# Who makes the low parts of the attention rows: GpSimd or VectorE

## The diff under test

The function `ao_low` moves from GpSimd's program to VectorE's, with the same operands, shape, waits and increments. VectorE makes the first two low parts before its loop, behind the low part of the router weights, and then one between the statistics and the norm of a tile (`slots` of an earlier tile comes after it), and one between `h3_low` and `route_experts`. GpSimd keeps the root and the scatters.

```diff
--- before.py
+++ after.py
@@ -1600,12 +1600,6 @@
 
     @block.gpsimd
     def _(pool):
-        def ao_low(q):
-            tt, hf = q // 2, q % 2
-            pool.wait_ge(a_hi, q + 1)
-            pool.tensor_tensor(AS[q][1], A[tt % 2][:, hf * hh:(hf + 1) * hh, :], f32(AS[q][0]),
-                               ALU.subtract).then_inc(a_lo, 1)
-
         def root(tt):
             pool.wait_ge(ln3, 3 * tt + 3)
             pool.tensor_tensor(rstd[tt % 2][:], var[tt % 2][:], eps_pow[:], ALU.pow).then_inc(rstd3, 1)
@@ -1628,21 +1622,12 @@
             pool.dma_start(raw[(e + 1) % 2], t["w_exp"][e + 1]).then_inc(pool_in[e % 2], 16)
 
         pool.sem_inc(a_lo, 1)
-        ao_low(1)
-        ao_low(2)
         pool.wait_ge(fill_in, 16 * NBLK // NT)
         for tt in range(NT):
             root(tt)
-            if 2 * tt + 3 < 2 * NT:
-                ao_low(2 * tt + 3)
             if tt >= 2:
-                scatter(tt - 2, 0)
-                scatter(tt - 2, 1)
-            if 2 * tt + 4 < 2 * NT:
-                ao_low(2 * tt + 4)
-            if tt >= 2:
-                scatter(tt - 2, 2)
-                scatter(tt - 2, 3)
+                for k in range(TOPK):
+                    scatter(tt - 2, k)
         for tt in range(NT - 2, NT):
             for k in range(TOPK):
                 scatter(tt, k)
@@ -1892,6 +1877,12 @@
             else:
                 dve.tensor_copy(pos_si[:], pos_s[:]).then_inc(sorted_made, 1)
 
+        def ao_low(q):
+            tt, hf = q // 2, q % 2
+            dve.wait_ge(a_hi, q + 1)
+            dve.tensor_tensor(AS[q][1], A[tt % 2][:, hf * hh:(hf + 1) * hh, :], f32(AS[q][0]),
+                              ALU.subtract).then_inc(a_lo, 1)
+
         def product(m):
             dve.wait_ge(silu_made, m + 1)
             wait(dve, hid_lo, m - 1)
@@ -1907,12 +1898,17 @@
         dve.sem_inc(y_landed, 1)
         dve.wait_ge(gate_hi, 1)
         dve.tensor_tensor(gate.lo[:], gate_f[:], f32(gate.hi[:]), ALU.subtract).then_inc(gate_lo, 1)
+        dve.wait_ge(a_lo, 1)
+        ao_low(1)
+        ao_low(2)
         for j in range(2):
             dve.wait_ge(keep["ao_out"][j], 16 * NGRP // 2)
         free(dve.memset(seen[0][:], 0.0))
         dve.wait_ge(con_in, 64)
         for tt in range(NT):
             x2_stats(tt)
+            if tt < NT - 1:
+                ao_low(2 * tt + 3)
             if tt >= 2:
                 slots(tt - 2)
             norm(tt)
@@ -1921,6 +1917,8 @@
             if tt >= 1:
                 route_groups(tt - 1)
             h3_low(tt)
+            if tt < NT - 2:
+                ao_low(2 * tt + 4)
             if tt >= 1:
                 route_experts(tt - 1)
             if tt == 1:
```

## What the kernel has to compute

```python
def _L0_attn_ref(hidden_states, w_qkv, w_o):
    ...
    out = jnp.einsum('bhqk,bkhd->bqhd', attn, v).reshape(b, s, HQ * D)
    return jnp.einsum('bso,ho->bsh', out, w_o)          # HQ * D = 2048 -> 512
...
x = x + _L0_attn_ref(_layernorm(x, axis=-1), L0_attn_w_qkv, L0_attn_w_o)
x = x + _L0_ffn_ref(_layernorm(x, axis=-1), ...)        # 16 experts, 4 chosen per token, and a shared one
```

## Where the time went without the edit

| what | value |
|---|---|
| median of three runs | 1463.95 us (1459.25 to 1467.0) |
| the profiled execution's own time, and its span | 1467.53 us, 1465.5 us |
| busy share of the span: TensorE, VectorE, ScalarE, GpSimd | 92%, 55%, 50%, 39% |
| low part of a half tile on GpSimd (L1606), 128x1024 | 15 times, 2.34 to 2.52 us each |
| start of VectorE's addition of tiles 0 to 7 (L1783) | 1044.40, 1057.39, 1074.47, 1089.20, 1103.24, 1117.27, 1131.31, 1144.52 us |
| the seven intervals between them | 12.99, 17.08, 14.73, 14.04, 14.03, 14.04, 13.21 us |

### One profiled run, no edit

One profiled execution on the slowest core, in us unless ns is written; L12 is line 12 of the kernel. 1 busy time (PEld: TensorE's weight loads), 2 busy tenths in 40 slices (PEclk: granted clock), 3 DMA queues, 4 the chain that ended last, 5 costly groups with the idle time before them and its releaser, 6 DMA issues. The chain is left out here.

```text
span 1465.5 us, 22812 instructions
## 1 busy us (share of the span) xinstructions
PE 1347.0 (92%) x7136; PEld 1104.2 (75%) x7136; DVE 802.9 (55%) x1372; ACT 728.0 (50%) x1736; POOL 574.7 (39%) x351
## 2 busy tenths in 40 slices
PE   5999799999999999999987999997989889999991
PEld 4777577878787878887866888886778768787770
DVE  4444465666666666666654444445399843432245
ACT  2444465565556565655544777777311213333330
POOL 2430323232332324141103333335356486328975
PEclk9998799999999999999998999999899999999996
DMA  5786432231414151513042334432543256545767
GB/s 211 255 270 199 158 130 80 101 122 65 164 50 179 43 186 43 186 43 115 1 175 72 101 109 137 136 108 101 225 158 115 87 205 206 179 129 209 251 197 221
DMA packets 78984, 209.66 MB, mean 143 GB/s; under 512 B 5888, under 2 KB 39168, under 8 KB 72960
## 3 DMA queue, kind: packets, MB, share of 16 engines
q1 hardware_dynamic: 69472, 163.65, 32.5%
q0 software_dynamic: 7136, 38.80, 8.0%
q10 hardware_dynamic: 2304, 6.29, 1.1%
HBM read 154.46 MB, written 92.01 MB: 168 GB/s over the span
## 5 line engine op out<-in xcount | busy, mean ns | idle before, releaser
L787 DVE TENSOR_TENSOR probsT_lo<-psTr,probsT_hi 128x512 fp32r<-128x512 f32 x256 | 176.7, 690 | 166.0 <-ACT probsT_hi L740 165.9
L740 ACT CAST probsT_hi<-psTr 128x512 fp32r<-128x512 f32 x256 | 150.0, 586 | 197.5 <-PE psTr L874 193.7
L874 PE MATMUL psTr<-ident,probs 128*128 128x128 f32 x1024 | 153.6, 274 | 12.0 <-DVE probsT_lo L787 5.9
L874 PEld LDWEIGHTS psTr<-ident,probs 128*128 128x128 f32 x1024 | 124.2, 141 | 51.4 <-DVE probsT_lo L787 14.6
L782 DVE TENSOR_REDUCE nmax<-psS 128x1 f32<-128x1024 f32 x128 | 155.4, 1215 | 13.3 <-DMA qe<-stage 7.0
L652 POOL TENSOR_TENSOR w_slots<-ctx_f,w_slots 128x512 fp32r<-128x512 f32 x32 | 41.3, 1290 | 279.3 <-ACT w_slots L703 279.3
L696 ACT ACTIVATE probs<-psS,nmax 128x1024 f32<-128x1024 f32 x128 | 143.6, 1122 | 14.4 <-DVE nmax L782 14.4
L79 PE MATMUL psS<-w_slots 128*128 128x512 f32 x256 | 113.3, 443 | 6.5 <-ACT probs L696 4.6
L79 PE MATMUL psV<-probsT_hi,w_slots 128*128 128x512 f32 x256 | 114.8, 448 | 0.6
L79 PE MATMUL bank<-w_slots,ao_first_hi 128*128 (+1 forms) x244 | 102.8, 421 | 7.1 <-POOL w_slots L1624 4.0
L1624 POOL TENSOR_TENSOR w_slots<-w_ahead,w_slots 128x3072 fp32r<-128x3072 f32 x15 | 102.5, 6836 | 1.2
(11 more groups left out here) (300 smaller groups left out, 3306.4 us busy)
## 6 DMA issues: line engine op xcount, KB each, us to landing
w_ahead<-w_exp POOLq DMA_DIRECT2D x14, 1536.0 KB, 7.7
qe<-stage SPq DMA_DIRECT2D x16, 1024.0 KB, 6.8
w_slots<-qe SPq DMA_DIRECT2D x15, 1024.0 KB, 4.9
wraw<-w_pairs SPq DMA_DIRECT2D x8, 1792.0 KB, 9.5
early<-xs SPq DMA_DIRECT2D x47, 256.0 KB, 3.0
xs<-h_rows SPq DMA_DIRECT2D x47, 256.0 KB
early<-ctx SPq DMA_DIRECT2D x16, 512.0 KB, 9.5
ao<-attn_out SPq DMA_DIRECT2D x32, 256.0 KB, 3.0
```

The source lines that it names most:

```text
L740: act.copy(PT[k % PTN].hi[:], psT[slot][:]).then_inc(turned_hi, 1)
L787: dve.tensor_tensor(out, psT[slot][:], f32(hi), ALU.subtract).then_inc(turned_free, 1)
L874: last = pe.transpose(psT[slot][:, q * P:(q + 1) * P], src(q), ident[:])
```

## A guess before measuring

TensorE, at 13.1 us a tile, was to become the bound instead of VectorE. Gains of 1.1 us (tile 2), 2.6 (tile 3), 0.9 each (tiles 4 to 6) and 0.1 (tile 7), given as 6.6 us, meant 1457.5 us, range 1452.5 to 1462.5.

## Timing with the edit

About level: a run takes 0.37% less time than it did.

| what | before | after |
|---|---|---|
| median of 20 runs each | 1465.18 us (1459.25 to 1469.6) | 1459.18 us (1456.05 to 1462.31) |
| ratio, after to before | | 0.9963, 95% interval 0.9952 to 0.9974 |
| profiled execution, span | 1465.5 us | 1458.7 us |
| VectorE's additions of tiles 0 to 7 | 1044.40 to 1144.52 us | 1044.67, 1057.33, 1073.07, 1087.13, 1100.32, 1113.49, 1126.66, 1139.83 us |
| the seven intervals | 12.99, 17.08, 14.73, 14.04, 14.03, 14.04, 13.21: 100.12 us | 12.66, 15.74, 14.06, 13.19, 13.17, 13.17, 13.17: 95.16 us |

The kernel is 0.37% faster, 0.0037 x 1465 = 5.4 us (3.8 to 7.0 by the interval). In the profiled executions the stage is 100.12 - 95.16 = 4.96 us shorter.

A forecast was written before the change was run, and what follows sets the result against it.

The forecast's parts named there:

- The main cause: Tiles 3 to 6: each GpSimd low part holds VectorE up by about 2 us, some 4.1 us a tile.
- VectorE paces tiles 3 to 6, and TensorE takes over at 13.1 us: Stage: VectorE's tile falls from 14.04 to about 12.2 us, under TensorE's 13.1 us, so TensorE becomes the bound.
- the feared case: Stage: VectorE's queue waits, TensorE stalls each tile at half clock; 9 us longer, 1473 us; slower by over 0.5%: chance 0.06.
- The norm: In a tile: ends about 4.5 us after the addition instead of 5.6, before TensorE's first half ends at 5.45 us.
- The price of a subtraction on VectorE: In each tile: one added subtraction of 128x1024 costs about 1.12 us, two cost 2.24 us.
- The terms of the sum: Stage gains: tile 2 1.1 us, tile 3 2.6 us, tiles 4 to 6 0.9 us each, tile 7 0.1 us.
- The term that failed: tile 3: Tile 3 gains 2.6 us by a shorter wait for the transpose and less time at half clock behind it.
- The stage's gain is passed on to the end: Behind the stage: all that follows starts from its end, so the 6.6 us is passed on.
- The head: Stage start: VectorE makes tile 0's second half behind the router weights, about 1038.4 us, before TensorE wants it at 1038.7 us.

## Review

### Why the prediction was right in its result, and which steps of it failed

The prediction was 1457.5 us, 6.6 us less than before, with 1452.5 to 1462.5 us as the range, and 0.54 for within 0.5%. Measured: 1459.18 us, 5.4 us less by the ratio of 0.9963 (0.9952 to 0.9974). The terms of its sum, as written, add up to 6.5 us, not 6.6. The stage they stand for gained 4.96 us in the profiled executions, so the range of 10 us was wide enough to hide that one of them was 1.9 us too large.

**The main cause.** In the kernel before, GpSimd's subtractions of 128x1024 held up VectorE's operations on SBUF until they ended, and VectorE set the pace of the stage. The cast of 4 columns took 2.41 us beside such a subtraction and 0.17 us without it, the comparison 2.32 and 0.42 us. The change takes 4.14 us of holds a tile from VectorE and adds two subtractions, 2.45 us; VectorE falls below TensorE, and the steady tile goes from 14.04 to 13.17 us. What shows that the holds were the cause: with extra subtractions of 128x1024 on GpSimd, whose result nothing used, put into the changed kernel at the old places, the steady tile took 15.16 us and the kernel 1473.51 us, 0.49% more than before the change, though VectorE's norm waited for GpSimd no longer than without them. Had the gain come from a shorter queue on GpSimd, this kernel would have stayed at 1459 us.

By the trace a held instruction did its work when the one that held it had ended: the cast ended 0.03 us and the comparison 0.29 us behind GpSimd's subtraction, and in the kernel with the extra subtractions one of 1.22 us on VectorE ended 1.08 us behind. With this agrees the Trainium skill, "SBUF — State Buffer", section "Summary: rules for kernel authors": where a VectorE instruction has two SBUF inputs and the GpSimd instruction reads SBUF, "the second one to issue **fully blocks** until the first finishes". The comparison, both of whose inputs lie in SBUF, is such an instruction. The cast has one input; that it is held too is what its 2.41 us against 0.17 us show.

**VectorE paces tiles 3 to 6, and TensorE takes over at 13.1 us.** This was forecast, and it is right: VectorE's tile of 14.04 us was to fall to about 12.2 us, and its work in a tile of 13.19 us was 12.2 us, the rest waits. Three tiles took 13.17 us and one 13.19, and TensorE was busy in all of 52.70 us at its full clock, so the feared case, in which TensorE waits for a low part in each tile and the kernel takes 1473 us, did not come. The norm ended 4.5 us after the addition, as forecast, and TensorE began the transposes 5.64 us after it. With the low parts left out altogether the same tiles took 52.68 us. So of the 1.7 us a tile that VectorE won, only 0.87 us could count. With one of the two low parts moved alone the kernel took 1460.48 us (ratio 0.9966, 0.9951 to 0.9982): the second move buys idle time only.

**The price of a subtraction on VectorE.** Estimated at 1.12 us from 3.36 us for three times the width, measured 1.22 us. It made no difference, as VectorE had the room.

**The terms of the sum.** Tile 2 was to gain 1.1 us and gained 1.34; tiles 4 to 6 were to gain 0.9 us each and gained 0.85, 0.86 and 0.87; tile 7 was to gain 0.1 us and gained 0.04. Tile 1 gained 0.33 us that the sum didn't have, as its transpose, too, no longer comes behind a held norm.

**The term that failed: tile 3.** It was to gain 2.6 us, "a shorter wait for the transpose and less time at the half clock behind it". It gained 0.67 us, and all of that came ahead of the transposes: they began 4.86 us after the addition of tile 2 instead of 5.53 us. TensorE's own wait became shorter, from 4.2 to 2.4 us, but 1.1 us of that came because the addition of tile 2 stood earlier against TensorE's matmuls, and that shows in tile 2. From the transposes to the next addition the tile took 9.20 us in both kernels, as the time at the lower clock did not shrink: 3.4 us at a mean granted clock of 0.51 before, 3.5 us at 0.57 after. With the low parts left out and the clock at 1.00 the same stretch took 7.60 us. So 1.6 us of the missing 1.9 us is the lower clock that was to go. Most of the rest is a pause of VectorE between the addition of tile 2 and its statistics, 0.53 us instead of 0.16; four variants of the changed kernel that were run show 0.5 us there too, and its cause is open.

The wait itself comes from the shared expert's low part, 3.36 us of VectorE in one tile, which the change leaves where it was. With that subtraction spread over four tiles, tiles 2 and 3 took 13.34 and 13.35 us instead of 15.74 and 14.06, without the wait and with the granted clock at 1.00. But the length of the wait alone doesn't say whether the lower clock follows. With one of the two low parts moved alone TensorE waited 3.1 us at this place, longer than with both, and its clock stayed at 1.00; tile 3 took 13.37 us. What decides it is open, and as each kernel was profiled once, it can't be said how often the changed kernel pays this.

**The stage's gain is passed on to the end.** Right as far as it can be seen. The stage won 4.96 us and the kernel 5.4 us (3.8 to 7.0). The two profiled executions differ by 6.8 us; of the part behind the stage, 2.1 us, nothing can be put down to the change, as six executions scatter by 4.5 us there.

**The head: the other step that failed.** At the start of the stage VectorE was to have the low part of tile 0's second half ready at about 1038.4 us, just before TensorE wants it at 1038.7 us. It was done at 1038.78 us, and TensorE's next matmul, due at 1037.92 us, began 0.92 us late. The router weights came 0.4 us later in this execution, the subtraction took 0.1 us longer than estimated, and TensorE was ready 0.8 us earlier, as its clock happened to rise 1.6 us sooner than in the profiled execution before. So the change makes TensorE depend at this place on a load, that of the router weights, which it didn't depend on before. How much that costs differs from one execution to the next: the four variants, which all start the stage as the changed kernel does, show TensorE idle for 0.4, 0.2, 0 and 0 us there, against 0.76 us here. The sum had nothing for it.

### What to carry to other kernels

Before moving work between GpSimd and VectorE, look for short VectorE operations that take 2 us beside a GpSimd operation: what such a move is worth is the holds less the added work, and the whole of it only down to the pace of the next engine. Look also for one long operation in one round of a pipeline: where it makes TensorE wait, a lower clock behind the wait can cost again (1.6 us here), and splitting it over the rounds that have room took the wait away here (15.74 and 14.06 us became 13.34 and 13.35 us in the stage; what the whole kernel gained by it was too small to tell). Don't count on the lower clock to shrink with the wait. Where an engine is freed below the pace of the next one, stop: the second half of this change brought nothing that could be measured.

### What the runs showed of the hardware that had not been expected

- The hold works in the other direction as well: GpSimd's root of one column (128x1) took 1.47 us in the median beside VectorE's subtraction and 0.57 us without it. The one root in the changed kernel with no subtraction beside it, that of the last tile, took 0.57 us. It cost TensorE nothing: in tiles 0 and 1 the norm waited 0.4 us for the root, but was still early enough, and in tile 2, where TensorE did wait for the norm, the root had ended 0.3 us before it began.
- GpSimd's issue of indirect transfers, too, took longer beside VectorE's subtractions. A scatter mostly takes 0.96 us; one that began at 1095.37 us, within VectorE's subtraction from 1094.98 to 1096.21 us, took 1.66 us, and one that began 0.3 us ahead of a 3.34 us subtraction of 128x3072 took 4.47 us. The kernel before shows the same beside its own subtraction of 128x3072, 2.96 us.
- TensorE's waits for the normalised tile and the clock behind them, one profiled execution each: 5.3 us with the extra subtractions on GpSimd (mean granted clock 0.50 over the next 3.4 us), 4.2 us before the change (0.51 over 3.4 us), 2.4 us with it (0.57 over 3.5 us), but 3.1 us with one low part moved and 0.4 us with none made, both at 1.00. So the longer wait wasn't always the one with the lower clock behind it.
